# Cross-attention queries ahead of the context's other products, and attention stacks laid out by DMA: one change to a twelve-layer decoder kernel

**Profiler page.** How to read it: one execution, slowest core, us unless ns; L and a number is a source line. 1 busy time by engine, 2 the same in 40 slices (tenths; PEclk the granted TensorE clock), 3 DMA queues, 4 the chain that set the end, 5 groups by cost and what they waited for, 6 DMA issues and landing times.

```text
span 335.2 us, 5175 instructions; the slowest of 8 cores (330.2 to 335.2 us)
## 1 busy us (share of the span) xinstructions
PE 299.8 (89%) x1909; PEld 188.4 (56%) x1909; DVE 180.5 (54%) x388; ACT 169.4 (51%) x347; POOL 58.3 (17%) x79
## 2 busy tenths in 40 slices
PE   6797799999988879989899889997989798999887
PEld 2476688654436325555556548963455464546685
DVE  0654465286566677767777348616841215614452
ACT  2435453367442657757577545544664173633422
POOL 1533079303669500000000000000000000000000
PEclk9699899999999999999999999999999999999999
DMA  7995000000000000000000046000000000000000
GB/s 183 325 326 190 0 2 3 0 0 2 0 0 0 1 2 0 3 2 0 2 3 0 3 159 242 0 2 1 0 2 0 0 0 2 3 0 0 2 0 8
DMA packets 2328, 12.30 MB, mean 37 GB/s; under 512 B 512, under 2 KB 640, under 8 KB 1920
## 3 DMA queue, kind: packets, MB, share of 16 engines
q1 hardware_dynamic: 2304, 11.98, 10.8%
HBM read 11.91 MB, written 0.07 MB: 36 GB/s over the span
## 4 chain that ended last, share of the span: by engine, by line
PE 59%; DVE 17%; ACT 9%; issue 8%; POOL 3%; DMA 3%; SPq 1%; DVEq 0%; ACTq 0%; POOLq 0%
PE psum L806 5%; PE psum L1339 5%; PE psum L1320 3%; PE psum L1219 3%; PE psum L218 3%; PE psum L742 3%; PE psum L989 3%; PE psum L1400 3%; POOL big L1111 3%; DMA w_sb<-in_weights 3%; PE psum L230 2%; PE psum L755 2%; PE psum L1323 2%; ACT squares L243 2%; PE psum L2105 2%
## 5 line engine op out<-in xcount | busy, mean ns | idle before, releaser
L218 PE MATMUL psum<-ident 128*128 128x512 bf16 x188 | 49.7, 379 | 0.0
L1461 DVE TENSOR_REDUCE negmax<-psum 128x1 f32<-128x384 f32 (+3 forms) x48 | 28.6, 598 | 11.8 <-PE psum L1323 11.5
L989 PE MATMUL psum<-x_pad,w_sb 128*128 128x512 f32 x64 | 29.3, 598 | 0.5 <-DVE big L1061 0.5
L1428 ACT ACTIVATE expd<-psum,negmax 128x384 f32<-128x384 f32 (+3 forms) x41 | 21.1, 541 | 13.8 <-DVE negmax L1461 13.5
L218 PEld LDWEIGHTS psum<-ident 128*128 128x128 bf16 x188 | 18.1, 99 | 16.0 <-issue 1.8
L806 PE MATMUL psum<-vals,probT 128*128 128x27 f32 (+7 forms) x148 | 20.5, 276 | 0.0
L852 DVE TENSOR_REDUCE smax<-psum 128x4 f32<-128x308 f32 x28 | 13.2, 472 | 12.4 <-PE psum L742 12.4
L1766 POOL MEMSET big<- 128x4 f32 x1 | 0.1, 105 | 112.8 <-DVE x_pad L309 112.8
L806 PEld LDWEIGHTS psum<-vals,probT 128*128 128x128 f32 (+1 forms) x148 | 18.4, 191 | 2.1 <-issue 2.0
L742 PE MATMUL psum<-kheads,qT 128*128 128x308 f32 (+1 forms) x72 | 19.1, 383 | 0.3
L989 PEld LDWEIGHTS psum<-x_pad,w_sb 128*128 128x128 f32 x64 | 11.4, 190 | 13.2 <-issue 8.6
(11 more groups left out here) (383 smaller groups left out, 621.1 us busy)
## 6 DMA issues: line engine op xcount, KB each, us to landing
w_sb<-in_weights SPq DMA_DIRECT2D x1, 3264.0 KB, 12.3
w_sb<-in_weights SPq DMA_DIRECT2D x1, 2048.0 KB, 16.9
w_sb<-in_weights SPq DMA_DIRECT2D x1, 1104.0 KB, 19.8
w_sb<-in_weights SPq DMA_DIRECT2D x1, 896.0 KB, 9.1
w_sb<-in_weights SPq DMA_DIRECT2D x1, 832.0 KB, 21.5
w_sb<-in_weights SPq DMA_DIRECT2D x1, 720.0 KB, 22.8
w_sb<-in_weights SPq DMA_DIRECT2D x1, 704.0 KB, 10.6
ints_sb<-in_ints SPq DMA_DIRECT2D x1, 512.0 KB, 11.0
```

What stands on the lines that cost most here:

```text
L218: nc.tensor.matmul(bank[b].rearrange("p (n c) -> p n c", n=4), ident16[:, :], ident16[:, :].unsqueeze(1).broadcast_to([P, 4, P]), start=Tr ...
L989: nc.tensor.matmul(bank[n], w("l0f_w1", 512 * e + P * blk, 512 * e + P * blk + P), x_all, start=True, stop=True)\
L1428: ins = nc.scalar.activation(l1a_exp[u % 3][:, keys * n:keys * n + keys], bank[u % 3][:, keys * n:keys * n + keys], ACT.Exp, bias=negmax[u ...
L1461: nc.vector.tensor_reduce(negmax[u % 3][:, 0:nh], bank[u % 3][:, 0:nh * keys].rearrange("p (h k) -> p h k", h=nh), X, ALU.max, negate=True ...
```

**Starting point.**

| what | us |
|---|---|
| median of 3 runs | 337.59 (337.55 to 338.29) |
| the profiled execution's own time | 337.22 |
| its span on the slowest core (5) | 335.2 |
| spans of the eight cores | 330.2 to 335.2 |
| PE busy in the span | 299.8 (89%) |
| DVE, ACT, POOL busy | 180.5, 169.4, 58.3 |
| granted TensorE clock, by core | 0.985 to 1.000 |

**Task.**

```python
x = _layernorm(x + _L0_attn_ref(x, ...))                     # 0: gated causal convolutions
x = _layernorm(x + _L0_xattn_ref(x, ctx_1024, ...))          # 1: l0x
x = _layernorm(x + _L0_ffn_ref(x, ...))                      # 2: mixture of experts
x = _layernorm(x + _L1_attn_ref(x, ...))                     # 3: l1a
...

def _L0_xattn_ref(x, context, ...):
    xn, cn = _layer_norm(x, g1, b1), _layer_norm(context, g2, b2)
    q = xn @ Wq
    k, v = jnp.split(cn @ Wkv, 2, axis=-1)
    ...                                                      # 8 heads
    attn = jax.nn.softmax(einsum(q, k) * scale, axis=-1)
    return einsum(attn, v) @ Wout + bout

def _L1_attn_ref(x, ...):
    cq, ckv = _gelu(x @ wq + bq), _gelu(x @ wkv + bkv)
    q = _gelu(_apply_rope(x @ wqr + bqr, cos, sin))          # 16 heads of 8
    k = _gelu(_apply_rope(x @ wkr + bkr, cos, sin))
    v = ckv @ wv + bv
    scores = jnp.where(causal, -jnp.inf, einsum(q, k) / math.sqrt(8))
    return einsum(jax.nn.softmax(scores, axis=-1), v) @ wo + bo
```

**Patch.** In layer 1 the first stream's queries are made before the key features, the later output blocks and the late products; the second stream's queries, the features, output blocks and late products are done inside the attention's steps. PSUM banks change with that. In layer 3 the stacks of the first four heads (four stacks) are made by matmul as before; the other twelve are written from the parts to a tensor in memory and read back by SyncE's DMAs, 12 writes and 16 reads. The heads are renumbered (the pairs are head h and h+8) and the order of the products changes. Each of the first ten units gets one matmul of constants (128 x 512, bf16) whose result nobody reads. The output groups of `out_pe` go to other banks.

```diff
+        def ctx_keys_pe(pe):
+            pe.wait_ge(sig("ctx_normed"), 1)
+            pe.wait_ge(sig("out_kept"), OUT_FIRST_KEPT)
+            loaded(pe, "l0x_kv")
+            for n in range(4):
+                mm = nc.tensor.matmul(bank[3][:, M * n:M * n + M], w("l0x_kv", P * n, P * n + P), ctx_n[:, 0:M], start=True, stop=True)
+            mm.then_inc(sig("ctx_products"), 1)
...
+        OUT_STEP, LATE_STEP, ROUND_STEP = 1, 4, 5
+
+        def ctx_beside_pe(pe, step):
+            if step == 0:
+                l0x_q_pe(pe, 1)
+            if step == 1:
+                ctx_features_pe(pe)
+            if OUT_STEP <= step < OUT_STEP + 3:
+                n = step - OUT_STEP + 1
+                if n < 3:
+                    l0x.wait(pe, "q_kept", 2)
+                    pe.wait_ge(sig("l0x_q_kept_too"), 2)
+                else:
+                    pe.wait_ge(sig("out_kept"), OUT_FIRST_KEPT + 1)
+                out_pe(pe, n)
+            if step == 2:
+                pe.wait_ge(sig("ctx_vals_kept"), 1)
+                x_ready(pe, batch[1], 1)
+            if step == LATE_STEP:
+                ctx_late_pe(pe)
+            n = step - ROUND_STEP
+            if 0 <= n < len(L3_ROUNDS):
+                pe.wait_ge(sig("ctx_kept"), 4 + n)
+                for i, (half, j) in enumerate(L3_ROUNDS[n]):
+                    mm = nc.tensor.transpose(bank[7][0:rows_of(j), P * i:P * i + P], feats3[:, half, P * j:P * j + rows_of(j)], ident)
                 mm.then_inc(sig("ctx_products"), 1)
...
+        def ctx_beside_act(act, step):
+            if step == 0:
+                l0x_q_keep(act, act_copy, 1, 0).then_inc(sig("cross_q_kept"), 1)
+            if step == 2:
+                ctx_act(act)
+            if OUT_STEP <= step < OUT_STEP + 3:
+                out_act(act, step - OUT_STEP + 1)
...
+        def ctx_beside_dve(dve, step):
+            if step == 0:
+                ctx_values_dve(dve)
+                l0x_q_keep(dve, nc.vector.tensor_copy, 1, 1).then_inc(sig("l0x_q_kept_too"), 1)
+            if step == LATE_STEP:
+                ctx_late_dve(dve)
...
         def l0x_pe(pe):
-            pe.wait_ge(sig("ctx_kept"), 4)
-            for n in (2, 3):
-                out_pe(pe, n)
+            ctx_values_pe(pe, 0)
             loaded(pe, "l0x_q")
-
-            pe.wait_ge(sig("ctx_vals2_kept"), 1)
-            pe.wait_ge(sig("out_kept"), OUT_KEPT)
-            for s, st in enumerate(batch):
-                pe.wait_ge(sig("pre_normed"), s + 1)
...
-            for st in batch:
-                x_ready(pe, st, 1)
-            cross_pe(pe, l0x, ctx_round_pe)
+            l0x_q_pe(pe, 0)
+            ctx_values_pe(pe, 1)
+            cross_pe(pe, l0x, ctx_beside_pe)
...
+        L1A_WARM_UNITS = 10
+
+        def l1a_head(s):
+            return HALF * (s % 2) + s // 2
...
-        PRODUCTS = [(0, 0), (0, 1), (1, 0), (1, 1), (0, 2), (2, 0), (1, 2), (2, 1)]
+        PRODUCTS = [(1, 0), (2, 1), (0, 2), (0, 0), (1, 1), (1, 2), (2, 0), (0, 1)]
...
+        BY_SELECT = 2
...
+        laid_out = nc.dram_tensor("laid_out", [2, 2, 3, 8, HALF - BY_SELECT, T], BF16).ap()
...
+        def l1a_stacks_out_sp(sp, which, s):
+            for b in range(2):
+                sp.dma_start(laid_out[which, b, s].rearrange("d n t -> n d t"),
+                             parts[which][ROWS * b + 8 * BY_SELECT:ROWS * b + ROWS, s, :]).then_inc(sig("l1a_laid_out%d" % which), 16)
+
+        def l1a_stacks_back_sp(sp, which):
+            sp.wait_ge(sig("l1a_laid_out%d" % which), 16 * 2 * 3)
+            for g0, g1, s in part_runs(which):
+                for b in range(2):
+                    sp.dma_start(stacks[which][ROWS * b + 8 * g0:ROWS * b + 8 * g1, BY_SELECT:, :],
+                                 laid_out[which, b, s:s + g1 - g0].rearrange("s d n t -> (s d) n t")).then_inc(sig("l1a_stacked_late"), 16)
+
+        def l1a_stacks_sp(sp):
+            for which in range(2):
+                sp.wait_ge(sig("l1a_gelu"), (2, 5)[which])
+                l1a_stacks_out_sp(sp, which, 0)
+            for which in range(2):
+                sp.wait_ge(sig("l1a_gelu"), 6 + which)
+                l1a_stacks_out_sp(sp, which, 1)
+            for which in range(2):
+                sp.wait_ge(sig("l1a_turned"), 9 + which)
+                l1a_stacks_out_sp(sp, which, 2)
+            for which in range(2):
+                l1a_stacks_back_sp(sp, which)
...
                     pair = max(heads) // 2
-                    pe.wait_ge(sig("l1a_stacked_dve"), pair + 1)
-                    pe.wait_ge(sig("l1a_stacked_act"), pair + 1)
+                    if pair < BY_SELECT:
+                        pe.wait_ge(sig("l1a_stacked_dve"), pair + 1)
+                        pe.wait_ge(sig("l1a_stacked_act"), pair + 1)
+                    else:
+                        pe.wait_ge(sig("l1a_stacked_late"), STACKED_LATE)
...
-                    if stack_at(u) is not None:
-
-                        turned = u // HG_UNITS - (u % HG_UNITS < STACK_STEPS[-1])
-                        if turned >= 1:
-                            pe.wait_ge(sig("self_divided"), turned)
-                        l1a_stack_pe(pe, stack_at(u))
+                    if u < L1A_WARM_UNITS:
+                        keep_clock_up(pe, 1, 6)
...
-                n = stack_at(step - 1)
-                if n is not None and stack_copier(n) == "dve":
-                    l1a_stack_keep(dve, nc.vector.tensor_copy, n)
...
@@ block.sync
+            l1a_stacks_sp(sp)
             x_ready(sp, batch[0], 4)
...
@@ block.tensor
-            ctx_features_pe(pe)
-            ctx_pe(pe)
-            out_pe(pe, 1)
+            ctx_keys_pe(pe)
             l0a_out_pe(pe)
-            ctx_late_pe(pe)
```

More of the change, by code:

```diff
@@ L449, in build_program @@
         value_bias2 = sb("value_bias2", [M, P])
-        OUT_GROUPS = ((3, range(0, 2)), (5, range(2, 6)), (4, range(6, 10)), (2, range(10, OUT_BLOCKS)))
+        OUT_GROUPS = ((3, range(0, 2)), (2, range(2, 6)), (3, range(6, 10)), (2, range(10, OUT_BLOCKS)))
         def out_pe(pe, n):
@@ L533, in vals0_psum @@
             at = sum(64 * len(heads_of(i, PART)) for i in range(j))
-            return bank[(0, 3)[half]][:, at:at + 64 * len(heads_of(j, PART))]
+            return bank[(4, 5)[half]][:, at:at + 64 * len(heads_of(j, PART))]
+        def ctx_keys_pe(pe):
[5 more added lines that the diff above has]
+            mm.then_inc(sig("ctx_products"), 1)
@@ L536, in ctx_features_pe @@
         def ctx_features_pe(pe):
-            pe.wait_ge(sig("l0a_biased"), 3)
+            x_ready(pe, batch[0], 1)
             loaded(pe, "l2x_k")
             for n in range(2):
-                nc.tensor.matmul(bank[2][:, M * n:M * n + M], w("l3x_fm", P * n, P * n + P), ctx_sb, start=True, stop=True)
-            nc.tensor.matmul(bank[2][:, 2 * M:3 * M], w("l1x_k"), ctx_sb, start=True, stop=True)
-            nc.tensor.matmul(bank[2][:, 3 * M:4 * M], w("l2x_k"), ctx_sb, start=True, stop=True).then_inc(sig("ctx_products"), 1)
@@ L545, in ctx_pe @@
[L545 to L560, removed]
+                nc.tensor.matmul(bank[7][:, M * n:M * n + M], w("l3x_fm", P * n, P * n + P), ctx_sb, start=True, stop=True)
@@ new lines, in ctx_features_pe, with ctx_values_pe @@
+            nc.tensor.matmul(bank[7][:, 2 * M:3 * M], w("l1x_k"), ctx_sb, start=True, stop=True)
+            nc.tensor.matmul(bank[7][:, 3 * M:4 * M], w("l2x_k"), ctx_sb, start=True, stop=True).then_inc(sig("ctx_products"), 1)
+        def ctx_values_pe(pe, half):
+            for j in range(PART_CHUNKS):
+                hs, rows = heads_of(j, PART), rows_of(j, PART)
+                at = 512 + 64 * (PART * half + hs[0])
+                mm = nc.tensor.matmul(vals0_psum(half, j)[0:rows, :], ctx_n[:, P * j:P * j + rows],
+                                      w("l0x_kv", at, at + 64 * len(hs)), start=True, stop=True)
+            if half == 1:
+                mm.then_inc(sig("ctx_products"), 1)
@@ L562, in ctx_late_pe @@
         def ctx_late_pe(pe):
-            pe.wait_ge(sig("ctx_vals_kept"), 1)
+            pe.wait_ge(sig("out_kept"), OUT_KEPT)
             for j in range(CHUNKS):
                 rows = rows_of(j)
-                nc.tensor.matmul(bank[j // 4][0:rows, P * (j % 4):P * (j % 4) + P], ctx_rep[:, P * j:P * j + rows], w("l1x_v"),
+                nc.tensor.matmul(bank[2 + j // 4][0:rows, P * (j % 4):P * (j % 4) + P], ctx_rep[:, P * j:P * j + rows], w("l1x_v"),
                                  start=True, stop=True)
-            nc.tensor.matmul(bank[1][0:M, 2 * P:3 * P], ctx_sb, centred_w("l2x_v"), start=True, stop=True).then_inc(sig("ctx_products"), 1)
+            nc.tensor.matmul(bank[3][0:M, 2 * P:3 * P], ctx_sb, centred_w("l2x_v"), start=True, stop=True).then_inc(sig("ctx_products"), 1)
@@ L572, in build_program @@
         L3_BLOCKS = [(n, j) for n in range(2) for j in range(CHUNKS)]
         L3_ROUNDS = [L3_BLOCKS[i:i + 4] for i in range(0, len(L3_BLOCKS), 4)]
[L575 to L579, removed]
```

(119 more changed lines are left out.)

10 lines of the change are left out of this document (1 added, 9 removed).

**After the run.** Faster: a run takes 1.2% less time than it did.

| what | before | after |
|---|---|---|
| median, us | 337.47 (10 runs) | 333.35 (10 runs, 332.06 to 334.36) |
| ratio, 95% interval | | 0.9877 (0.9855 to 0.9898) |
| profiled execution: own time, span | 337.22, 335.2 | 332.95, 331.2 |
| spans of the eight cores | 330.2 to 335.2 | 325.2 to 331.2 |
| layer 1: first scores to layer 2's first product, steady core (one whose granted clock held) | 28.5 | 34.3 |

The kernel is 4.1 us faster, where 9.5 us was forecast. In some executions the cores of a die show a lower clock and the kernel takes some per cent longer; the ratios, and the times given with the experiments, leave these out. The two last lines of the table are starts of TensorE's matmuls in the traces; they cut the program where the two changed layers begin and end, and do not depend on when a core starts.

A forecast was written before the change was run, and what follows sets the result against it. Both changed stages were taken as bound by TensorE's in-order queue. From 337.6 us, 3.5 us off for layer 1, 6.5 off for layer 3 and 0.5 added for late landing gave 328.1 us, range 323.5 to 333.5.

The forecast's parts named there:

- Taking twelve of sixteen stacks out of layer 3's loop: Layer 3's attention: twelve stacks at 0.65 us and about 2 us of stalls saved, less dummies and VectorE's cap; net 6.5 us.
- The stacks land near 134 us: Layer 3: sixteen reads end near 132 us, land near 134, needed about 135.5 at the thirteenth unit; 0.5 us allowed.
- A late landing costs its own length, 0 to 2 us: Layer 3, thirteenth unit's scores: stacks landing late from memory may cost 0 to 2 us; 0.5 us allowed.
- Ten dummies in the first units cost 2.2 us: Layer 3: ten dummy matmuls, each a third of a stack, give back 2.2 us of the saving.
- Layer 1 gains 3.5 us: First cross-attention: scores at about 28.5 us, not 36.9; moved work meets about 2.5 us of loop idle time; 3.5 us gained.
- The strongest way to be slower: Layer 3: stack transfers need several times their issue time, thirteenth unit waits some 12 us, clock falls; about 340 us, slower 0.05.

**Why the prediction was partly right: the direction held, the size did not.**

The kernel was forecast at 328.1 us and took 333.35 us: 4.1 us gained of 9.5. **The main cause is the late landing of the stacks read back from memory, together with TensorE's clock, which falls in that wait on half of the cores.** With the transfers left out, and later heads made to use the first four stacks, so that the work on TensorE stays the same, the kernel takes 0.9741 of the time before instead of 0.9877, so 4.6 us hang on them. The forecast had allowed 0.5 us; so 4.1 of the 5.4 us that are missing lie here. The rest is mainly layer 1.

- *Taking twelve of sixteen stacks out of layer 3's loop saves 7.8 us of matmuls and 2 us of stalls, less 2.2 for ten dummies and 1 for VectorE: 6.5 us net.* Right in the sum; its terms were not tested one by one. First scores to layer 4's queries fell from 73.0 to 66.1 us, by 6.9 us, once the transfers were left out with the dummies kept.
- *The stacks land near 134 us, just ahead of the thirteenth unit at about 135.5 us, and cost 0.5 us.* This is the step that failed. The landing was taken as a fixed couple of microseconds after the last issue. It was 8.1 us on the slowest core, because 1536 KB went in reads of 48 to 144 KB at 91 to 212 GB/s from 122 to 132 us, with the DMA engines 0.94 to 1.00 busy in the first six of these ten microseconds; with half of the bytes and as many issues no core waited and the kernel was at 0.9742. The issues are not what was late: a write took 0.70 us and a read 0.37 us, where 0.54 us was assumed for each, and the last read was issued 8.9 us after the first scores, where 9.7 was forecast. In time from the first scores (at 122.3 us on the slowest core before, at 118.0 us after) the unit was forecast for 13.2 and came at 13.1 us with the transfers left out or halved; the landing was forecast for 11.7 us and came at 16.7 us on the slowest core and at 14.6 to 15.9 us on the others. That the trace shows 134.7 us, close to the 134 us forecast, is chance: the whole stage had moved ahead by 4.3 us.
- *A late landing costs its own length, 0 to 2 us.* It cost up to twice its length. On the slowest core the wait was 3.6 us, and the stage was 73.3 us, 7.2 above the 66.1 us without transfers. The other 3.6 us is work done at half clock (1.2 GHz) from about 134.5 to 144.5 us. The four cores that kept their clock took 66.1 us plus their wait of 1.4 to 2.1 us, to within 0.1 us; the four that lost it, after waits of 2.1 to 3.6 us, took 0.9 to 3.6 us more than that. Ten dummies of 2.2 us put in that wait kept the clock on all cores and brought the stage to 68.3 to 68.7 us and the kernel to 0.9810. The Trainium skill, "TensorE: Matmul & The Clock Gate", Part 1, says that the throttled state is the default and that activity releases it; the trace agrees, with 0.50 granted behind the idle stretch and 1.00 again after some ten microseconds of work on the slowest core.
- *Ten dummies in the first units cost 2.2 us.* Right as work, wrong as a price here. Without them the kernel was no faster (0.9906). Most cores still waited at the thirteenth unit, for up to 3.2 us; on four cores the clock fell at about 120 us already, on one of them for some 17 us, and behind the wait it fell on six.
- *Layer 1 gains 3.5 us: scores start 8.4 us earlier, and the loop has 2.5 us of idle time for 6.8 us of moved work.* This is the second step that failed. (These terms give 4.1 us; 3.5 was written.) The first half is the slowest core's figure. Its first scores were at 36.9 us, the others' at 32.0 to 34.4 us, because its clock had been low ahead of the stage and at the queries. On cores whose clock held the head start was some 5 us, and the loop then grew by 5.8 us (28.5 to 34.3). On a core whose clock held, the loop took in 6.5 us of work and its idle time shrank by 0.7 us only, from 2.2 to 1.5 us. TensorE's busy time from 16 us to layer 2 is 40.3 us before and after, and its idle time 4.2 and 4.9 us: the change moved idle time and did not fill it. Alone, it gave a ratio of 0.9963, about 1.2 us. Where these come from was not tested by a run of its own. What the traces show is that the clock falls at the queries less often: with layer 1 as before on 8 of 16 cores in two traces (5.2 us to the first scores for 3.5 or 3.6), with the new order on 4 of 48 in six traces (4.4 to 4.6 us for 2.8 or 2.9).
- *The strongest way to be slower was a wait of some 12 us with the clock lost.* It came in kind, but smaller: waits of 1.4 to 3.6 us, with the clock lost on four of eight cores.

Layer 1's change alone gave 1.2 us and layer 3's alone about 2 us (two runs, 335.1 and 336.64 us, no interval), both together 4.1 us; whether they add up is not shown. With layer 3's change alone the clock fell after the wait on seven of eight cores, and at layer 1's queries on six. Why the same wait costs the clock on one core and not on another stays open.

**What to carry to other kernels.**

Moving work off a bound engine by way of memory trades it for a deadline: work out the landing from bytes at the rate that such small transfers reach, as well as from issues, and set it against the consumer's start on a core whose clock held. The Trainium skill, "DMA: Bandwidth & Descriptors", Rules for kernel authors, asks for 128 partitions and at least 1 MiB in a transfer for full bandwidth; the runs agree, with 120 to 212 GB/s for reads of 48 to 144 KB on 8 to 24 partitions beside 322 to 328 GB/s for the weights' large loads. Reordering work ahead of an engine that is busy 90% of a stage moves its idle time about; count busy and idle over the whole stage, on a core whose clock held, before counting a head start as a gain. A short wait on TensorE may cost as much again in clock (3.6 us of wait and 3.6 us of slower work here), so put dummies into the wait itself, where they cost least.

**What the runs showed of the hardware that was not expected.**

- A DMA issue took 0.70 us for a write of 48 partitions by 1 KB and 0.37 us for a read of 8 to 24 partitions by 6 KB on the same queue (0.42 us on some other cores).
- With rows of 6 KB the reads kept the DMA engines 0.94 to 1.00 busy at 120 to 212 GB/s; with rows of 3 KB they were 0.47 busy at 126 GB/s. At the same 120 to 126 GB/s the engines were thus busy twice as long with the longer rows. Why was not tested.
- After waits of 1.5 to 3.6 us TensorE worked some 3 to 10 us at half clock, and after others of 1.2 to 2.1 us not at all.
